# Output weights folded with the query and centring weights, and a new order of work up to the second norm

## The diff under test

The host now gives the output weights untransposed. On chip, PE multiplies them by query weights (already centred) and by the centring matrix in one pass, VectorE scales the product by the norm weights (`ret_q`), and the query and the centred sums are accumulated in PSUM from `og` times `ret_q` and the input times the old matrices. `sumT` and its copies are gone. Weight products, table load, square sums, casts and copies change places on all engines, and the second half's Exp, sums and values are worked whole and no longer in two chunks.

```diff
         wide_ident = sb("wide_ident", [P, P])
-        centre_sb = sb("centre", [D, D])
-        centre = centre_sb[:, :]
+        query_and_centre = sb("query_and_centre", [D, 2, D])
+        query_w, centre = query_and_centre[:, 0, :], query_and_centre[:, 1, :]
...
-        ret_w = sb("ret_w_sb", [P, 2, D])
-        query_w = sb("query_w_sb", [D, D])
+        ret_q = sb("ret_q_sb", [P, 2, 2, D])
...
-        sumT = sb("sumT_sb", [D, J, P])
...
         QK_BANK = O_BANK = SUM1 = (6, 7)
-        V_BANK = KEY_BANK = VALUE_BANK = 4
-        G_BANK = WARM_BANK = 5
-        QUERY_W_BANK = 1
-        SSQ_BANK = (2, 3)
-        SUM_T_BANK = RAW_Q_BANK = (4, 5)
+        V_BANK = KEY_BANK = VALUE_BANK = QUERY_W_BANK = 4
+        G_BANK = WARM_BANK = RET_Q_BANK = 5
+        SSQ_BANK = (0, 2)
+        RAW_Q_BANK = (4, 5)
         MAX_BANK = (0, 2)
         RATE_ROWS_BANK = 0
         MAX_T_BANK = (1, 3)
         ST_BANK = (4, 0)
-        SUMS_BANK, AV_BANK = (4, 6, 4), (5, 7, 5)
-        TOKENS_OF = (slice(0, P),), (slice(0, P // 2), slice(P // 2, P))
-        CHUNKS = [(j, o) for j in range(J) for o in TOKENS_OF[j]]
+        SUMS_BANK, AV_BANK = (4, 6), (5, 7)
...
+            act.wait_ge(s["v_proj"], 1)
+            act.activation(v[:, 0, :], bank[:, V_BANK, 0:VD], ACT.Copy).then_inc(s["v_kept"], 1)
             rot_out(0)
-            act.wait_ge(s["v_proj"], J)
-            v_out(0)
-            v_out(1)
-            rot_out(1)
             act.wait_ge(s["g_proj"], 2)
             act.activation(gate[:, :, :], bank[:, G_BANK, :].rearrange("p (n t) -> p n t", n=2), ACT.Silu).then_inc(s["gate"], 1)
-            act.wait_ge(s["key_proj"], 1)
+            rot_out(1)
+            act.preload_act_table_set("natural_log_exp_and_others")
+            act.wait_ge(s["value_kept"], 2)
             act.activation(key[:, :], key_ps, ACT.Copy, scale=XD ** -0.5).then_inc(s["key_kept"], 1)
-            act.preload_act_table_set("natural_log_exp_and_others")
...
             square(0)
+            heads_rate(0)
             square(1)
-            heads_rate(0)
             heads_rate(1)
-            act.wait_ge(s["query_w"], 1)
-            act.activation(query_w[:, :], query_w_ps, ACT.Copy).then_inc(s["query_w_kept"], 1)
             def raw_q_out(j):
                 act.wait_ge(s["raw_q"], j + 1)
@@ -384,21 +369,18 @@
             raw_q_out(0)
             sum1_squared(0)
-            act.wait_ge(s["sumT"], 2)
-            act.activation(sumT[:, 1, :], sumT_ps(1), ACT.Copy).then_inc(s["sumT_kept_act"], 1)
             raw_q32_out(0)
+            sum1_out(0)
             raw_q_out(1)
             sum1_squared(1)
-            sum1_out(0)
             raw_q32_out(1)
             sum1_out(1)
             act.wait_ge(s["maxT"], 1)
             act.activation(maxT[:, 0, :], maxT_ps(0), ACT.Copy).then_inc(s["maxT_kept"], 1)
             for j in range(J):
                 act.wait_ge(s["x_scoresT"], j + 1)
-                for o in TOKENS_OF[j]:
-                    act.activation(probsT[:, j, :, :, o], bank[:, ST_BANK[j]:ST_BANK[j] + 4, 0:2 * P].rearrange("p b (a t) -> p b a t", a=2)[:, :, :, o],
-                                   ACT.Exp).then_inc(s["exp"], 1)
+                act.activation(probsT[:, j, :, :, :], bank[:, ST_BANK[j]:ST_BANK[j] + 4, 0:2 * P].rearrange("p b (a t) -> p b a t", a=2),
+                               ACT.Exp).then_inc(s["exp"], 1)
...
+            dve.wait_ge(s["v_proj"], J)
+            dve.tensor_copy(v[:, 1, :], bank[:, V_BANK, VD:2 * VD]).then_inc(s["v_kept"], 1)
...
-            dve.wait_ge(s["mid_loaded"], 16)
-            dve.wait_ge(s["norm_w_scaled"], 1)
-            dve.tensor_scalar(ret_w[:, :, :], w_ret_o.rearrange("p (n c) -> p n c", n=2), norm_w4[:, 0:1], None, ALU.mult).then_inc(s["ret_w_scaled"], 1)
...
-            dve.wait_ge(s["value_proj"], 1)
+            dve.wait_ge(s["weights_proj"], 1)
+            dve.tensor_copy(query_w[:, :], query_w_ps).then_inc(s["query_w_kept"], 1)
             dve.wait_ge(s["v_zeros"], 1)
             for w in range(2):
                 rows = slice(XK * w, XK * w + XK)
                 to = v_bd[rows, :, :]
                 dve.tensor_copy(bass.AP(to.tensor, to.offset + w * XD, [list(to.ap[0]), [2 * STRIP, STRIPS], [STRIP + SLOT, 2], [1, XD]]),
                                 value_ps[rows, :].rearrange("p (g m w c) -> p g m w c", m=2, w=2, c=XD)[:, :, :, w, :]).then_inc(s["value_kept"], 1)
...
+            dve.wait_ge(s["ret_q"], 1)
+            dve.wait_ge(s["norm_w_scaled"], 1)
+            dve.tensor_scalar(ret_q[:, :, :, :], bank[:, RET_Q_BANK, :].rearrange("p (n w c) -> p n w c", n=2, w=2), norm_w4[:, 0:1], None, ALU.mult)\
+               .then_inc(s["ret_q_kept"], 1)
             gated(0)
+            scaled(0)
+            gated(1)
             cut = E * D // 2
             dve.wait_ge(s["ffn_loaded"], 16)
             dve.tensor_copy(ffn_r[:, 0, 0:cut], ffn_w[:, 0:cut]).then_inc(s["ffn_w_hi"], 1)
-            gated(1)
-            scaled(0)
-            dve.wait_ge(s["sumT"], 1)
-            dve.tensor_tensor(sumT[:, 0, :], sumT_ps(0), xT[:, tokens(0)], ALU.add).then_inc(s["sumT_kept"], 1)
+            dve.tensor_copy(ffn_r[:, 0, cut:], ffn_w[:, cut:]).then_inc(s["ffn_w_hi"], 1)
             scaled(1)
-            dve.tensor_copy(ffn_r[:, 0, cut:], ffn_w[:, cut:]).then_inc(s["ffn_w_hi"], 1)
...
-            def attended(n):
-                j, o = CHUNKS[n]
-                dve.wait_ge(s["sums"], n + 1)
-                dve.reciprocal(inv[:, j, o], bank[:, SUMS_BANK[n], o]).then_inc(s["inv"], 1)
-                dve.wait_ge(s["inv"], n + 1)
-                dve.wait_ge(s["av"], n + 1)
-                dve.tensor_tensor(att[:, j, o], bank[:, AV_BANK[n], o], inv[:, j, o], ALU.mult).then_inc(s["att"], 1)
-            for n in range(3):
-                attended(n)
+            def attended(j):
+                dve.wait_ge(s["sums"], j + 1)
+                dve.reciprocal(inv[:, j, :], bank[:, SUMS_BANK[j], 0:P]).then_inc(s["inv"], 1)
+                dve.wait_ge(s["inv"], j + 1)
+                dve.wait_ge(s["av"], j + 1)
+                dve.tensor_tensor(att[:, j, :], bank[:, AV_BANK[j], 0:P], inv[:, j, :], ALU.mult).then_inc(s["att"], 1)
+            attended(0)
+            attended(1)
...
             def stats(k, j, x):
                 dve.bn_stats(ln[k - 2]["stats"][:, j, :], x).then_inc(s[f"stats{k}"], 1)
@@ -700,19 +685,24 @@
             pe.wait_ge(s["second_loaded"], 16)
             v_proj(0)
-            v_proj(1)
+            g_proj(0)
+            g_proj(1)
             pe.wait_ge(s["ident_made"], 1)
             rot_T(0)
-            g_proj(0)
+            pe.wait_ge(s["v_kept"], 1)
+            v_proj(1)
             pe.wait_ge(s["rotT_kept"], 1)
             ret_scores(0, 0, 0, "far_scores")
             rot_T(1)
-            g_proj(1)
             pe.wait_ge(s["mid_loaded"], 16)
+            pe.wait_ge(s["late_loaded"], 16)
+            pe.wait_ge(s["centre_made"], 1)
             pe.wait_ge(s["v_kept"], 2)
-            mm(key_ps, w_xk, ctxT[:, 0:XK]).then_inc(s["key_proj"], 1)
+            mm(key_ps, w_xk, ctxT[:, 0:XK], skip_group_check=True)
+            mm(query_w_ps, centre, w_xq, skip_group_check=True)
+            mm(value_ps, ctxT, w_xv, skip_group_check=True).then_inc(s["weights_proj"], 1)
             pe.wait_ge(s["decayed"], 1)
@@ -741,9 +731,18 @@
                 last = head_out(0, n, 0, probs[:, n, :], True, True)
             last.then_inc(s["ret_out"], 1)
-            pe.wait_ge(s["late_loaded"], 16)
-            pe.wait_ge(s["key_kept"], 1)
-            mm(value_ps, ctxT, w_xv, skip_group_check=True).then_inc(s["value_proj"], 1)
+            pe.wait_ge(s["query_w_kept"], 1)
+            pe.wait_ge(s["gate"], 1)
+            for n in range(2):
+                last = mm(bank[:, RET_Q_BANK, n * 2 * D:(n + 1) * 2 * D], w_ret_o[:, n * P:(n + 1) * P], query_and_centre[:, :, :].rearrange("p n c -> p (n c)"))
+            last.then_inc(s["ret_q"], 1)
+            pe.wait_ge(s["eps_rounded"], 1)
+            pe.wait_ge(s["block_made"], 2)
+            pe.wait_ge(s["decayed"], 2)
+            sums_eps(0)
+            square_sums(0)
             pe.wait_ge(s["v_decayed"], 2)
             pe.wait_ge(s["decayed"], 2)
             for n in range(2):
@@ -757,53 +756,48 @@
                 last = head_out(1, n, 1, probs1[:, n, 1, :], False, True)
             last.then_inc(s["ret_out"], 1)
-            pe.wait_ge(s["eps_rounded"], 1)
-            pe.wait_ge(s["block_made"], 2)
-            sums_eps(0)
+            def raw_query_x(j):
+                mm(raw_q_ps(j), query_w[:, :], xT[:, tokens(j)], stop=False, skip_group_check=True)
+            def token_sums_x(j):
+                pe.wait_ge(s["gated"], j + 1)
+                mm(sum1_ps(j), xT[:, tokens(j)], centre, stop=False, skip_group_check=True)
+            token_sums_x(0)
+            pe.wait_ge(s["ret_q_kept"], 1)
+            raw_query_x(1)
+            pe.wait_ge(s["decayed"], 3)
```

(81 more changed lines are left out.)

## The computation

```python
# retention: 4 heads, 32 wide for q and k, 64 wide for v
scores = einsum('bhtd,bhsd->bhts', rot(q), rot(k)) * decay_mask
o   = einsum('bhts,bhsd->bhtd', scores, v)
o_n = o * rsqrt(mean(o * o, -1) + EPS) * g_norm_w
ret = (o_n * silu(x @ Wg.T)) @ Wo.T
x1  = layernorm(x + ret)                 # norm 1
# cross-attention: 16 heads, 8 wide
q, k, v = x1 @ w_q.T, ctx @ w_k.T, ctx @ w_v.T
x2  = layernorm(x1 + softmax(q k.T / sqrt(8)) v @ w_o.T)   # norm 2
# then the expert layer and norm 3
```

## Where the time went without the edit

| | before |
|---|---|
| median of 3 runs | 42.79 us (42.57 to 42.87) |
| profiled execution, its own time | 42.59 us |
| span in the profile (slowest core) | 40.6 us (cores 39.6 to 40.6) |
| busy PE / VectorE / ScalarE / GpSimd | 32.5 / 25.9 / 18.0 / 13.9 us |
| chain that ended last | PE 58%, VectorE 18%, ScalarE 7%, issue 6% |
| granted TensorE clock, mean of core 0 | 0.989 |

### Profiler output for the unedited kernel

The page is one execution under the profiler, slowest core; times in us unless marked ns, Lnnn a source line. Parts: engine busy times, 40 slices in busy tenths (PEclk is TensorE's granted clock), DMA queues, the critical chain, the costliest instruction groups (busy, mean ns, idle before and its releaser), DMA issues.

```text
span 40.5 us, 925 instructions; the slowest of 8 cores (39.6 to 40.6 us)
## 1 busy us (share of the span) xinstructions
PE 32.5 (80%) x326; PEld 25.6 (63%) x326; DVE 25.9 (64%) x98; ACT 18.0 (44%) x46; POOL 13.9 (34%) x28
## 2 busy tenths in 40 slices
PE   0999999999999945998698988894899999790000
PEld 0766878487787833957496967661798899660000
DVE  1896358835799046375855099987579899527700
ACT  0191000559953790658245598000448995130000
POOL 3920600074994000086997000055000193004600
PEclk9999999999999999999999999999999999999999
DMA  0079969850000000000000000000000000000021
GB/s 0 16 259 344 171 157 269 247 164 21 0 0 0 0 0 0 0 16 0 0 8 0 0 16 0 0 0 0 0 0 0 0 0 0 0 0 0 0 87 42
DMA packets 1451, 1.84 MB, mean 45 GB/s; under 512 B 420, under 2 KB 932, under 8 KB 1448
## 3 DMA queue, kind: packets, MB, share of 16 engines
q1 hardware_dynamic: 1296, 1.72, 15.7%
q10 hardware_dynamic: 152, 0.08, 0.8%
HBM read 1.66 MB, written 0.13 MB: 44 GB/s over the span
## 4 chain that ended last, share of the span: by engine, by line
PE 58%; DVE 18%; ACT 7%; issue 6%; POOL 3%; POOLq 1%
PE bank L669 56%; DVE inv_sb L550 5%; POOL ln_rate L280 3%; ACT h_sb L415 3%; DVE ln_stats L559 3%; DVE acc L644 2%; ACT diag L432 2%; DVE queryT_sb L536 1%; PE bank L693 1%; POOLq L71 1%; DVE ln_mv L565 1%; DVE og L507 1%; ACT rms L361 1%; DVE x L575 1%; DVE y L575 1%
## 5 line engine op out<-in xcount | busy, mean ns | idle before, releaser
L280 POOL TENSOR_TENSOR ln_rate<-ln_var,minus_half 128x1 f32<-128x1 f32 x4 | 2.2, 549 | 8.1 <-DVE ln_var L570 8.0
L669 PE MATMUL bank<-warm 128*128 128x256 bf16 x16 | 3.6, 419 | 1.0 <-DVE warm L443 1.0
L669 PE MATMUL bank<-ffn_r,x_r 128*128 128x512 f32 (+1 forms) x18 | 3.7, 352 | 0.0
L669 PEld LDWEIGHTS bank<-warm 128*128 128x128 bf16 x16 | 2.2, 146 | 1.9 <-DVE warm L443 1.0
L530 DVE TENSOR_REDUCE neg_max<-bank 128x8 f32<-128x512 f32 x4 | 2.6, 685 | 0.9 <-PE bank L669 0.9
L669 PEld LDWEIGHTS bank<-ffn_r,x_r 128*128 128x128 f32 x18 | 2.8, 189 | 0.4
L550 DVE RECIPROCAL inv_sb<-bank 128x64 f32<-128x64 f32 (+1 forms) x3 | 2.1, 684 | 1.6 <-PE bank L669 1.6
L318 POOL TENSOR_TENSOR diag<-ident,w_all 128x128 f32<-128x128 f32 x4 | 1.5, 410 | 4.3 <-DVE w_all L632 4.3
L400 ACT ACTIVATE probsT<-bank 128x512 f32<-128x512 f32 (+1 forms) x3 | 2.1, 738 | 1.9 <-PE bank L669 1.9
L280 POOL TENSOR_TENSOR rate_sb<-ssq,minus_half 128x1 f32<-128x1 f32 x2 | 1.1, 558 | 5.1 <-ACT sq L380 5.1
L415 ACT ACTIVATE h_sb<-bank 128x512 f32<-128x512 f32 x4 | 2.4, 594 | 0.9 <-PE bank L669 0.8
(11 more groups left out here) (142 smaller groups left out, 84.5 us busy)
## 6 DMA issues: line engine op xcount, KB each, us to landing
ffn_pack<-ffn_dram SPq DMA_DIRECT2D x1, 580.0 KB, 7.8
mid_pack<-mid_dram SPq DMA_DIRECT2D x1, 320.0 KB, 5.5
first_pack<-first_dram SPq DMA_DIRECT2D x1, 256.0 KB, 2.9
second_pack<-second_dram SPq DMA_DIRECT2D x1, 256.0 KB, 3.6
late_pack<-late_dram SPq DMA_DIRECT2D x1, 128.0 KB, 6.7
out_dram<-y SPq DMA_DIRECT2D x2, 64.0 KB, 1.6
small_pack<-small_dram ACTq DMA_DIRECT2D x1, 72.5 KB, 3.1
eps_loaded_sb<-eps_dram ACTq DMA_DIRECT2D x1, 10.0 KB
```

What stands on the lines that cost most here:

```text
L280: pool.tensor_tensor(rate, var_eps, minus_half[:, 0:var_eps.shape[-1]], ALU.pow).then_inc(done, 1)
L669: return pe.matmul(o, l, r, start=start, stop=stop, **k)
```

## Forecast, written ahead of the run

A serial chain passing between engines, mostly through TensorE, was taken to bound the kernel. Savings of 1.0 + 0.9 + 0.2 = 2.1 us were to take 42.8 to 40.7 us, range 39.9 to 41.9 us.

## Timing with the edit

Faster: a run takes 0.72% less time than it did.

| | before | after |
|---|---|---|
| median of 42 runs | 42.79 us (42.55 to 43.40) | 42.66 us (42.17 to 45.87) |
| ratio after / before | | 0.9928, 95% interval 0.9908 to 0.9948 |
| profiled execution, its own time | 42.59 us | 42.56 us |
| its span | 40.6 us (cores 39.6 to 40.6) | 40.6 us (cores 39.8 to 40.6) |
| busy PE / VectorE / ScalarE / GpSimd | 32.5 / 25.9 / 18.0 / 13.9 us | 34.4 / 27.1 / 17.4 / 14.3 us |

The change is 0.7% faster, 0.3 us, where 2.1 us were forecast.

A forecast was written before the change was run, and what follows sets the result against it.

The forecast's parts named there:

- the shorter path: From og to the query matmuls: reading og directly saves 1.16 us, second accumulated matmul returns about 0.15 us; net 1.0 us.
- the new order: Earlier first Square and square sums ready the first og some 1.5 us earlier; 0.9 us counted, as PE works in order.
- whole reciprocals: End of attention: three reciprocals become two of 0.96 us, one multiplication goes, last Exp no longer split; 0.2 us gained.
- fall into gaps: Added weight matmuls, query-weight copy, wide product scaling and earlier expert-weight casts fit idle time of VectorE and PE; no cost counted.
- two accumulated matmuls instead of one: At the queries: each takes one more accumulated matmul, giving back about 0.15 us of the 1.16 us saved.
- The way to the other side: Near scores behind late weights' load and added weight matmuls: PE held 2.5 us more, about 43.2 us; slower by over 1%: 0.05.

## Looking back

### Why the prediction was wrong

The prediction had three terms: 1.0 us from the shorter path between the gated head outputs (og) and the queries, 0.9 us from the new order, 0.2 us from whole reciprocals, and it took the added work to fall into gaps. The time forecast was 40.7 us, measured were 42.66 us, a gain of 0.3 us.

The main cause of the small gain is the fold, that is, output weights multiplied by query and centring weights on chip: it adds 1.5 us of matmuls to TensorE, which the new order leaves only 0.8 us of idle time. The new order with the old form of the matmuls took 42.09 us, 0.9858 of the kernel before in runs side by side, a gain of 0.6 us; with the fold on top the ratio is 0.9928, so the fold gives half of it back, 0.3 us.

**The fold: forecast 1.0 us gained, measured 0.28 us lost.** This is the step that failed. I said that each query takes two accumulated matmuls instead of one and that this gives back 0.15 us. The fold doubles the matmuls of the centred sums as well, adds the input in four and forms the product in two wide ones: 3.5 us of TensorE for 2.0 us. From the first transposes (of the rotated queries and keys) to the second norm the kernel took 18.70 us with the new order alone and 18.98 us with the fold; with the fold but without forming the product it took 18.37 us. So the product costs 0.61 us, and the rest of the fold gains 0.33 us, although it is 0.66 us of matmuls longer. By these numbers the shorter path is worth about 1.0 us, as I said (an estimate), and the work that I had priced at 0.15 us costs about 1.3 us. The queries start no sooner for it: 1.34 us after og is there with the change, 1.30 us before.

**"Falls into gaps": wrong for TensorE.** The kernel before did have gaps: two extra matmuls of 0.43 us each left its 19.70 us from the first transposes to the second norm as they were. But the new order closes much of them. From the first transposes to the first reciprocal of the attention sums TensorE was idle for 1.77 us before and for 0.82 us with the new order alone (core 1), and this time can't be spent a second time on the fold. With both, 0.04 us are left; forming the product twice lengthened TensorE's unbroken piece from 13.99 to 14.85 us and the kernel to about 43.4 us. I added a saving on the path to a saving from order as if TensorE had room for both.

**The new order: forecast 0.9 us, measured about 0.8 us behind the first transposes; the reciprocals: forecast 0.2 us, measured 0.22 us.** The new order alone shortens the way from first transposes to second norm by 1.00 us, the reciprocals' part (read from the traces) included. Behind the transposes these two sizes held, one of them not by its mechanism: I had og ready 1.5 us earlier and took off a part for the wait behind the second half's square sums, while og starts 0.9 us earlier after the transposes with the order alone, and 0.6 us earlier with the fold. In time the order alone gave 0.6 us for both terms, not 1.1, because it also loses time ahead of the transposes.

**Ahead of the transposes: not in the sum, about 0.4 us lost.** Behind the first transposes the changed kernel wins 0.72 us, in total 0.3 us. Between the landing of the second load and the transposes three projections of 0.43 us now stand and not two. With the third put behind the transposes the kernel took 42.63 us, 0.3 us less than before, and won 0.32 us behind the transposes: within the noise nothing is lost ahead of them any more, but the total is the same, as the projection takes 0.40 us there too, where TensorE has no gap left. The traces show half of the loss directly: from the start of the first of these projections to the transposes it is 1.20 us before, 1.39 us with three of them and 1.21 us with the third moved (medians of the cores). The stretch behind the transposes is full because the products of the values and of the query weights (0.22 us each) now stand where the second gate projection stood before; moving them back was not tried, so what that would give stays open.

**The way to the other side.** I had named a late load of weights that holds TensorE for 2.5 us ahead of the near scores (the last of retention's scores). In the traced execution of the changed kernel they start 2.32 us behind the first transposes, and 2.35 us before the change, so it did not occur. It did so in small on two cores of other kernels: where that load, or the one before it, landed late (at 8.47 us with the order alone, at 8.94 us without product and input terms), the way to the second norm was 0.34 and 0.57 us longer than on the other cores.

### What to carry to other kernels

Where a fold shortens a path, write down the matmul time of both forms, with every accumulated term and the product itself, and set it against the idle time of that engine as it will be after the other changes, not as it is now. Gaps that a better order will close are not there for added work. And whether an engine has room is tested cheaply by adding to it: 0.86 us of needless matmuls cost one kernel nothing and the other 0.87 us.

### What the runs showed of the hardware

One VectorE operation was almost four times as long in one place as in another. The scaling of the output weights (128x256, from SBUF to SBUF) took 0.38 us before, when GpSimd was on its second decay product (core 0):

```profile
8.39 1.19 POOL L287 TENSOR_TENSOR v_decayed_sb<-v,small_pack 128x256 f32<-128x256 f32 x2 [3.51 <-ACT v L333]
...
9.34 0.38 DVE L491 TENSOR_SCALAR ret_w_sb<-mid_pack,norm_w 128x256 f32<-128x256 f32 x1
```

With the new order and the old form it ran beside GpSimd's key product (core 1):

```profile
10.92 1.91 POOL L287 TENSOR_TENSOR key_bd<-key,small_pack 128x1024 fp32r<-128x1024 f32 x1 [1.79 <-ACT key L345]
...
11.56 1.41 DVE L508 TENSOR_SCALAR ret_w_sb<-mid_pack,norm_w 128x256 f32<-128x256 f32 x1
```

What the two have in common is the end. The long one ended at 12.97 us, 0.15 us behind GpSimd's operation, and the short one at 9.72 us, again 0.15 us behind GpSimd's (9.58 us). On one core of the kernel with the order alone the scaling started 0.32 us later against GpSimd's operation; it took 1.10 us there and ended 0.15 us behind it, as on the seven others. A wider operation does the same: VectorE's cast of 128x512 expert weights takes 0.42 us with GpSimd idle, and 0.52 us before the change, where GpSimd's operation overlaps its first 0.24 us and it ends 0.28 us behind. The Trainium skill (SBUF — State Buffer, SBUF: two separate sides) says that GpSimd and those VectorE operations that run in a two-port mode, or have two inputs in SBUF, share a pair of ports under an exclusive lock, which whichever starts first holds for its whole instruction. All these cases agree with that. Spans on GpSimd are rough, the scaling was never alone, and no run took the GpSimd operation away, so the lock is argued from the ends and not shown by an experiment.

The changed kernel's scaling, twice as wide but read from PSUM, took 0.75 us beside the same key product and ended before it (12.63 to 13.38 us beside 11.65 to 13.56 us on core 6), so it did not wait for it. The order alone carried the long scaling and was faster than the fold all the same.
